# A third triple with epsilon in every norm's aggregate, and the same work queued in another order with finer waits

## The chip, the cores and the metric

One Trainium2 chip, all 8 of its cores. Each core runs the same program on its own 2 of the 16 batch rows, and no core speaks to another. The metric is the device time of the slowest core in microseconds, as the median over several executions. TensorE (PE in the profile) multiplies matrices, VectorE (DVE) and ScalarE (ACT) work on tiles, GpSimd (POOL) does likewise, and SyncE (SP) here only starts DMAs. Each engine works off its own list of instructions in order, and waits only on semaphores.

## What is computed

Two gated blocks over x of shape (16, 128, 128), with a text context of 77 rows. The reference, cut to its frame:

```python
x = x + tanh(g_xattn[0]) * L0_xattn(layernorm(x), ctx)   # top-32 attention, FiLM, s4d convolution, gelu MLP
x = x + tanh(g_ffn[0])   * L0_ffn(layernorm(x))          # 8 experts, top 2 of them weighted in
x = x + tanh(g_xattn[1]) * L1_xattn(layernorm(x), ctx)   # 16 heads of 8
x = x + tanh(g_ffn[1])   * L1_ffn(layernorm(x))          # 6 layers: windowed attention + gated MLP

def layernorm(x, g, b, eps=1e-05):
    m = x.mean(-1, keepdims=True)
    v = x.var(-1, keepdims=True)
    return (x - m) * jax.lax.rsqrt(v + eps) * g + b

for i in range(DEPTH):                                   # L1_ffn, DEPTH = 6
    x = attn_layer(shift_tokens(x), Wqkv[i], q_scale[i], k_scale[i], Wo[i]) + x
    x = ffn_layer(shift_tokens(x), ln_g[i], ln_b[i], W1[i], b1[i], W2[i], b2[i]) + x
```

All of it is fp32; only the constants of the attention band are bf16.

## The kernel before

A core holds its two batch rows in SBUF as X and XD, 128 tokens on the partitions by 128 features, for the whole run. It works in two parts.

**The first part** (L0_xattn, L0_ffn, L1_xattn) exists once for each batch row b, and the two are interleaved. Its steps carry these prefixes: `x0_` top-k attention with the FiLM (`x0_film_`); `step_`, `row_`, `wave_`, `kernel_` the s4d kernel, built once; `conv` its use in the frequency domain; `f0_` the MLP and the norm behind it; `route_` and `expert_` the eight experts; `x1_` the second cross attention, up to `x1_next_`, the norm that feeds the second part.

**The second part** is L1_ffn as 12 units: unit n is batch row n % 2 in layer n // 2. A unit projects queries and keys (`rows_of`), squares and sums them (`squared`, `squares_summed`), turns them (`multiplied`, `turned`), finds the inverse norms (`norms_inverted`, `norms_spread`, `queries_normed`, `keys_normed`), scores, takes maxima, exponentials (`exps`), sums, scales (`probs`), transposes (`probs_turned`), multiplies with the values (`outputs`, `projected`), adds the residual (`attended`), and runs the gated MLP behind a norm (`shifted`, `moments_out`, `root_of_variance`, `normed`, `normed_turned`, `gate_up`, `linear_up`, `down`). Unit n's scores run while unit n - 1's MLP does.

**A norm** is split over two engines. VectorE takes the statistics (bn_stats, which leaves two triples of count, mean and sum of squared deviations), aggregates them to mean and variance, and adds epsilon (`moments`, L155 to L162; in the units `moments_out`, L1910). GpSimd raises to the power -0.5 (`root`, L168; `root_of_variance`, L657). VectorE subtracts and multiplies (`centre`, L174; `normed`, L1852). There are 14 norms in the first part and one in each of the 12 units.

**The order of the work** is written out by hand: each engine's block defines its steps as small functions, and below them lists the calls, one after the other; what is listed first runs first, and a step that waits holds everything behind it on its engine. Only units 3 or 4 to 8 or 9 are loops. In the lists a name is followed by its batch row, unit or expert: `expert_up(0, 3)` is expert 3 for batch row 0.

**Fillers.** `array_kept_busy(stage, n)` (L821) puts n matmuls of zeros into TensorE's list; nothing reads them. The clock of TensorE is granted by the chip in two levels.

**ScalarE's function tables** are loaded by hand at chosen places (`exp_table`, `gelu_table`), since going from one function to another needs a load.

**GpSimd** also makes the rotary tables of the six layers, `layer_tables(l, x)` (L616); those of layer 0 wait until the first part has left the memory that they take (`P1v`, the last `x0_values_film`).

A step's semaphore counts up in the order of names given to `steps(...)`; `S.at(name, n)` is the count at which step `name` of round n is done. So the order in that list must be that of the calls.

## Time and profile before

| | us |
|---|---|
| median of 3 runs | 434.16 (432.16 to 435.45) |
| the profiled execution's own time | 434.16 |
| its span on the slowest core (core 7) | 432.4 |
| spans of cores 0 to 7 | 428.7, 430.6, 431.3, 432.1, 428.8, 429.8, 430.5, 432.4 |
| VectorE instructions | 739 |

From the page of core 7, busy time with its share of the span, and the busy share of 40 equal slices of 10.8 us in tenths, with the granted clock of TensorE (PEclk, tenths of full) below:

```profile
PE 352.7 (82%) x4058; PEld 286.6 (66%) x4058; DVE 283.2 (66%) x739; ACT 263.2 (61%) x830; POOL 173.2 (40%) x187
PE   0363966688798668999989999999999899989996
DVE  3997876644545945758575767676767575757652
ACT  5874102275853325495958686777768686858572
PEclk9996555999989988999999999999999999999999
```

Read it from left to right: the first four slices are loads, the s4d kernel's waves and ScalarE's phases; slices 5 to 15 are the rest of the first part; then the pattern of the units repeats every two slices until the last unit, which has nothing beside it.

### The profile page before, as it was taken

The numbers are of one execution on the slowest core, as the hardware profiler recorded it, in microseconds if no ns is written. First come the engines' busy times: TensorE is split into PE (matmuls) and PEld (weight loads), VectorE is DVE, ScalarE is ACT, GpSimd is POOL, SyncE is SP. The second block draws the span as 40 slices with busy tenths as digits, with TensorE's granted clock in tenths as the row PEclk, the third lists the DMA queues.
The fourth block names the chain that finished last, engine by engine and source line by source line (L and its number), as shares of the span: only waits on it lengthen the run. The fifth ranks groups of instructions, "written<-read, shape, count | busy, mean of one in ns | idle before, by whom it ended". The sixth has DMA issues, their size and how long they took to land.

```text
span 432.4 us, 10245 instructions; the slowest of 8 cores (428.7 to 432.4 us)
## 1 busy us (share of the span) xinstructions
PE 352.7 (82%) x4058; PEld 286.6 (66%) x4058; DVE 283.2 (66%) x739; ACT 263.2 (61%) x830; POOL 173.2 (40%) x187
## 2 busy tenths in 40 slices
PE   0363966688798668999989999999999899989996
PEld 0222844688597447677777777676868686868786
DVE  3997876644545945758575767676767575757652
ACT  5874102275853325495958686777768686858572
POOL 1304012314072712725872728273735353624400
PEclk9996555999989988999999999999999999999999
DMA  6999100000004200000160007000700070000000
GB/s 141 277 288 346 42 1 2 0 0 2 2 1 161 92 0 2 2 3 2 33 219 2 2 2 251 2 2 2 251 2 3 2 249 3 2 2 2 2 9 6
DMA packets 4324, 26.00 MB, mean 60 GB/s; under 512 B 971, under 2 KB 2100, under 8 KB 3252
## 3 DMA queue, kind: packets, MB, share of 16 engines
q1 hardware_dynamic: 4276, 25.34, 18.1%
q8 instruction: 32, 0.52, 0.5%
q14 instruction: 16, 0.13, 0.1%
HBM read 25.21 MB, written 0.13 MB: 59 GB/s over the span
## 4 chain that ended last, share of the span: by engine, by line
ACT 32%; PE 29%; DVE 7%; issue 3%; POOL 1%; POOLq 0%; ACTq 0%; DVEq 0%
ACT arena L1394 15%; PE pC L1071 5%; PE pD L1116 5%; PE pD L1125 5%; ACT L1366 4%; ACT L1377 3%; ACT arena L1388 3%; PE pC L1080 3%; ACT gate L1373 2%; ACT arena L1356 2%; PE pAB L933 2%; PE pAB L1103 2%; PE pAB L1092 2%; DVE arena L1810 1%; ACT xnT L1362 1%
## 5 line engine op out<-in xcount | busy, mean ns | idle before, releaser
L650 POOL TENSOR_TENSOR arena<-arena,rsum 128x512 f32<-128x512 f32 x44 | 45.6, 1040 | 96.7 <-DVE rsum L1886 96.5
L1394 ACT ACTIVATE arena<-pAB,nm 128x128 f32<-128x128 f32 x192 | 68.8, 408 | 0.1
L644 POOL TENSOR_TENSOR arena<-arena 128x512 f32<-128x512 f32 x48 | 60.0, 1270 | 15.5 <-DVE arena L1810 15.5
L1872 DVE TENSOR_REDUCE nm<-pAB 128x4 f32<-128x512 f32 x48 | 31.3, 681 | 33.6 <-PE pAB L1024 33.6
L1394 ACT ACTIVATION_READ_ACCUMULATOR arena<-pAB,nm 128x1 f32 x192 | 47.9, 249 | 0.0
L1356 ACT COPY arena<-pC 128x512 f32<-128x512 f32 x24 | 13.8, 589 | 36.9 <-PE pC L1071 36.9
L1810 DVE TENSOR_TENSOR arena<-pC,tables 128x1024 f32<-128x1024 f32 x26 | 30.8, 1219 | 4.9 <-ACT arena L1388 4.9
L1103 PE MATMUL pAB<-ident_sb,arena 128*128 128x128 f32 x192 | 28.2, 278 | 2.6 <-POOL arena L650 1.6
L1810 DVE TENSOR_TENSOR arena<-pD,tables 128x1024 f32<-128x1024 f32 x22 | 25.9, 1219 | 4.0 <-ACT arena L1388 4.0
L1402 ACT COPY arena<-pAB 128x512 f32<-128x512 f32 x46 | 26.2, 689 | 1.9 <-PE pAB L1103 1.1
L1065 PE MATMUL pC<-xsT,WL 128*128 128x128 f32 x208 | 26.0, 277 | 0.8 <-ACT xsT L1382 0.8
L1024 PE MATMUL pAB<-arena 32*128 32x128 f32 x768 | 26.1, 286 | 0.0
L1024 PEld LDWEIGHTS pAB<-arena 32*128 32x128 f32 x768 | 23.8, 196 | 2.9 <-issue 2.9
L1065 PEld LDWEIGHTS pC<-xsT,WL 128*128 128x128 f32 x208 | 24.4, 192 | 2.1 <-issue 1.2
L1103 PEld LDWEIGHTS pAB<-ident_sb,arena 128*128 128x128 f32 x192 | 21.3, 141 | 6.2 <-POOL arena L650 4.3
L1116 PE MATMUL pD<-arena 128*64 128x128 f32 x384 | 24.9, 277 | 0.2
L1543 ACT ACTIVATE arena<-pD,CO 128x128 f32<-128x128 f32 x64 | 18.0, 370 | 11.4 <-PE pAB L933 6.7
L1071 PE MATMUL pC<-WL,xsT 128*128 128x512 f32 x48 | 24.2, 621 | 0.7 <-DVE rnT L1832 0.7
L1125 PE MATMUL pD<-WL,arena 128*128 128x128 f32 x192 | 24.6, 281 | 0.0
L1377 ACT ACT_TABLE_LOAD x18 | 23.1, 1283 | 1.0 <-PEq L2637 0.7
L1125 PEld LDWEIGHTS pD<-WL,arena 128*128 128x128 f32 x192 | 22.3, 191 | 2.1 <-issue 1.7
L1116 PEld LDWEIGHTS pD<-arena 128*64 128x64 f32 x384 | 20.9, 136 | 4.0 <-ACT arena L1402 1.7
(330 smaller groups left out, 848.0 us busy)
## 6 DMA issues: line engine op xcount, KB each, us to landing
WL<-w_l SPq DMA_DIRECT2D x6, 2624.0 KB, 11.9
arena<-mw SPq DMA_DIRECT2D x1, 2048.0 KB, 16.8
WL<-mw SPq DMA_DIRECT2D x1, 2048.0 KB, 22.3
W<-w SPq DMA_DIRECT2D x1, 972.0 KB
R<-r SPq DMA_DIRECT2D x1, 840.0 KB, 9.0
W<-w SPq DMA_DIRECT2D x1, 568.0 KB, 10.4
rope_sb<-rope SPq DMA_DIRECT2D x1, 384.0 KB
B<-l_b SPq DMA_DIRECT2D x1, 384.0 KB
```

Source lines behind the costliest of these rows:

```text
L644: pool.tensor_tensor(r[:, 4 * x + 1 + half, :], r[:, 4 * x + 1 + half, :], r[:, 4 * x + 3 * (1 - half), :], ALU.add).then_inc(done[f"{name ...
L650: pool.tensor_tensor(prob[:, in_group(g), :], prob[:, in_group(g), :], rsum[:, in_group(g)].unsqueeze(2).to_broadcast([T, 4, T]), ALU.mult ...
L1024: ins = pe.matmul(group(g)[:, 128 * c:128 * c + 128], r[at, 1 + half, c, :], r[at, 5 + half, c, :], start=False, stop=(c == 3 and half == ...
L1065: ins = pe.matmul(rows(n, name)[:, 128 * c:128 * c + 128], weight(n, W_QKV + x * INNER + 512 * half + 128 * c, 128), xsT[:], start=True, s ...
L1071: pe.matmul(bank[f"v{j}"], xsT[:], weight(n, W_QKV + 2 * INNER + 512 * j, 512), start=True, stop=True).then_inc(done[f"v{j}"], 1)
L1103: ins = pe.transpose(group(g)[:, 128 * i:128 * i + 128], prob[:, 4 * g + i, :], ident[:])
L1116: ins = pe.matmul(bank[f"O{j}"][o:o + E, at:at + T], v[:, n % 2, E * h:E * h + E], probT[:, h, :], start=True, stop=True)
L1125: ins = pe.matmul(bank["y"], oT[:, c, :], weight(n, W_O + D * c, D), start=(c == 0), stop=(c == 7))
L1377: act.activation(warm[:, n:n + 1], zeros[:, 0:1], ACT.Exp)
L1394: ins = act.activation(prob[:, h, :], group(g)[:, 128 * (h % 4):128 * (h % 4) + 128], ACT.Exp, bias=nm[:, h:h + 1], accum_out=psums[:, h:h ...
L1810: dve.tensor_tensor(out_, src, tab, ALU.mult).then_inc(done[f"{name}m{b}"], 1)
L1872: dve.tensor_reduce(nm[:, in_group(g)], chunks(group(g)), AX.X, ALU.max, negate=True).then_inc(done[f"neg{g}"], 1)
```

## The change

Five things change together.

1. **Epsilon.** All eight norm buffers become rows of one tile, `norms`, of 12 numbers each: two triples from bn_stats, a third triple that GpSimd sets once (count 0, mean 0, deviations T x EPS), then mean, variance and root. The aggregate reads three triples, and its variance comes out with epsilon added. The separate addition goes, and GpSimd's root waits for the aggregate. Two memsets are added to GpSimd's start, and `x0_in` waits for all six.
2. **The order of the first part** on all four engines.
3. **The order of units 0 to 3 and 9 to 11.** The loops between have the same order as before; unit 3 leaves GpSimd's loop to be written out.
4. **Waits.** `scores` waits for the queries in units 0 to 2 and 10 as well as 11; `norms_spread(0)` waits for both value copies of unit 0; `next_residual(9)` waits for a value copy.
5. **Fillers.** 30 matmuls of zeros in the lists become 15.

The diff, cut to its core (in the lists the parts that the working below speaks of):

```diff
     body([(t - s, t - s) if 0 <= t - s < count else None for s in range(depth)])
 
 
-NORM = ["stats", "aggr", "eps", "xn"]
+NORM = ["stats", "aggr", "xn"]
+
+MEAN, ROOT, N_ALL = 9, 11, 12
 
 
 def normalise(dve, S, G, n, out, x, N):
@@ -154,24 +156,21 @@
 
 def moments(dve, S, G, n, x, N):
 
-    stats, mv, vv = N[:, 0:6], N[:, 6:8], N[:, 8:9]
-    dve.bn_stats(stats, x).then_inc(S.sem, S.step("stats"))
+    dve.bn_stats(N[:, 0:6], x).then_inc(S.sem, S.step("stats"))
     dve.wait_ge(S.sem, S.at("stats", n))
-    dve.bn_aggr(mv, stats).then_inc(S.sem, S.step("aggr"))
-    dve.wait_ge(S.sem, S.at("aggr", n))
-    dve.tensor_scalar(vv, mv[:, 1:2], EPS, None, ALU.add).then_inc(S.sem, S.step("eps"))
+    dve.bn_aggr(N[:, MEAN:MEAN + 2], N[:, 0:9]).then_inc(S.sem, S.step("aggr"))
 
 
 def root(pool, S, G, n, N, half):
 
-    pool.wait_ge(S.sem, S.at("eps", n))
-    pool.tensor_tensor(N[:, 9:10], N[:, 8:9], half, ALU.pow).then_inc(G.sem, G.step("root"))
+    pool.wait_ge(S.sem, S.at("aggr", n))
+    pool.tensor_tensor(N[:, ROOT:ROOT + 1], N[:, MEAN + 1:MEAN + 2], half, ALU.pow).then_inc(G.sem, G.step("root"))
 
 
 def centre(dve, S, G, n, out, x, N):
 
     dve.wait_ge(G.sem, G.at("root", n))
-    dve.tensor_scalar(out, x, N[:, 6:7], N[:, 9:10], ALU.subtract, ALU.mult).then_inc(S.sem, S.step("xn"))
+    dve.tensor_scalar(out, x, N[:, MEAN:MEAN + 1], N[:, ROOT:ROOT + 1], ALU.subtract, ALU.mult).then_inc(S.sem, S.step("xn"))
 
 
...
         CB = sb("CB", [T, B, NE])
-        N1, N2, N3a, N3c, N4a, N5a, N5e = (sb(name, [T, 11]) for name in ("N1", "N2", "N_f0", "N_f0_out", "N_moe", "N_x1", "N_x1_out"))
+        norms = sb("norms", [T, 8, N_ALL])
+        N1, N2, N3a, N3c, N4a, N5a, N5e, NU = (norms[:, i, :] for i in range(8))
 
         def w0(name, n=None, k=128):
...
-            pool.wait_ge(s_zero, 4)
+            pool.memset(norms[:, :, 6:8], 0.0).then_inc(s_zero, 1)
+            pool.memset(norms[:, :, 8:9], T * EPS).then_inc(s_zero, 1)
+            pool.wait_ge(s_zero, 6)
             def x0_root(b):
 
...
@@ -667,8 +667,9 @@
             x0_root(0)
             wave_turned()
             x0_root(1)
+            row_sines()
+            layer_tables(0, 0)
             x0_film_root(0)
-            row_sines()
             x0_film_affine(0)
             x0_film_out(0)
             f0_root(0)
...
             f0_affine(1)
+            context_spread(0)
             f0_out_root(1)
-            context_spread(0)
             f0_out_affine(1)
+            layer_tables(0, 1)
             route_root(1)
             x1_root(0)
             x1_probs(0)
-            layer_tables(0, 0)
             context_spread(1)
-            layer_tables(0, 1)
+            layer_tables(1, 0)
+            layer_tables(1, 1)
             x1_out_root(0)
             x1_root(1)
             turned(0, 0, 0)
-            layer_tables(1, 0)
-            layer_tables(1, 1)
+            turned(0, 0, 1)
             turned(0, 1, 1)
             x1_probs(1)
-            turned(0, 0, 1)
             turned(0, 1, 0)
             x1_out_root(1)
...
             turned(11, 1, 0)
+            turned(11, 0, 0)
             turned(11, 1, 1)
             root_of_variance(10)
-            turned(11, 0, 0)
             attended_kept(10)
+            root_of_variance(11)
             attended_kept(11)
-            root_of_variance(11)
 
         @block.tensor
         def _(pe):
...
                 pe.wait_ge(done["kn"], n + 1)
-                if n == UNITS - 1:
+                if n < 3 or n >= UNITS - B:
                     pe.wait_ge(done["qn"], n + 1)
                 for w in range(4):
                     for g in range(4):
...
                 if n == 0:
                     pe.wait_ge(A5o.sem, A5o.at("pT", B - 1))
+                    pe.wait_ge(done["vo0"], 1)
+                    pe.wait_ge(done["vo1"], 1)
                 for name, heads in (("qr", query_heads), ("kr", key_heads)):
                     for c in range(4):
                         if n:
...
             x0_keys(0)
-            x0_values(0)
+            x0_queries(0)
+            x0_scores(0)
             x0_values_film(0)
             x0_values(1)
-            x0_queries(0)
-            x0_scores(0)
-            x0_values_film(1)
-            array_kept_busy(0, 2)
             x0_turned(1)
+            array_kept_busy(0, 1)
             x0_keys(1)
-            array_kept_busy(0, 1)
             x0_queries(1)
-            array_kept_busy(0, 2)
             kernel_rows()
             x0_scores(1)
+            x0_values_film(1)
+            array_kept_busy(1, 2)
             x0_mean_turned(0)
             array_kept_busy(1, 1)
             kernel_placed()
             x0_film(0)
             kernel_transformed()
             conv_forward(0)
-            array_kept_busy(1, 2)
             conv_back(0)
             x0_mean_turned(1)
-            array_kept_busy(1, 2)
             x0_film(1)
             array_kept_busy(1, 2)
             f0_turned(0)
-            array_kept_busy(1, 1)
+            array_kept_busy(1, 2)
             f0_up(0)
             f0_down(0)
             conv_forward(1)
-            array_kept_busy(1, 7)
             conv_back(1)
-            array_kept_busy(1, 4)
+            array_kept_busy(1, 3)
             route_turned(0)
             context(0)
+            route_logits(0)
             expert_up(0, 0)
-            route_logits(0)
             expert_up(0, 1)
             f0_turned(1)
             expert_up(0, 2)
+            route_weights_turned(0)
             f0_up(1)
             expert_down(0, 0)
-            route_weights_turned(0)
-            expert_up(0, 3)
             route_bias(0)
             f0_down(1)
             expert_down(0, 1)
+            expert_up(0, 3)
+            expert_down(0, 2)
             expert_up(0, 4)
-            expert_down(0, 2)
+            expert_down(0, 3)
             expert_up(0, 5)
-            expert_down(0, 3)
-            context(1)
             expert_down(0, 4)
             expert_up(0, 6)
             expert_down(0, 5)
+            route_turned(1)
             expert_up(0, 7)
             expert_down(0, 6)
-            route_turned(1)
             expert_down(0, 7)
             expert_up(1, 0)
             route_logits(1)
             expert_up(1, 1)
-            expert_up(1, 2)
+            context(1)
             x1_turned(0)
             x1_queries(0)
             expert_down(1, 0)
             x1_scores(0)
+            expert_up(1, 2)
             route_weights_turned(1)
             route_bias(1)
             expert_up(1, 3)
+            expert_up(1, 4)
             expert_down(1, 1)
-            array_kept_busy(2, 1)
-            expert_up(1, 4)
             expert_down(1, 2)
             expert_up(1, 5)
-            expert_up(1, 6)
+            x1_probs_turned(0, 1)
             expert_down(1, 3)
-            x1_probs_turned(0, 1)
             x1_probs_turned(0, 0)
             expert_down(1, 4)
             x1_outputs(0)
+            expert_up(1, 6)
+            x1_projected(0)
             expert_down(1, 5)
-            x1_projected(0)
             expert_up(1, 7)
             expert_down(1, 6)
-            array_kept_busy(2, 1)
             expert_down(1, 7)
-            array_kept_busy(2, 1)
             next_turned(0)
             rows_of(0, 0, 0)
...
+            array_kept_busy(2, 3)
             x1_probs_turned(1, 1)
             x1_probs_turned(1, 0)
             values(0, 1)
-            norms_spread(0)
             x1_outputs(1)
             x1_projected(1)
+            norms_spread(0)
             scores(0)
             next_turned(1)
             rows_of(1, 0, 0)
...
             exp_table(0)
             step_sizes()
             row_phases()
+            magnitude()
             wave_phases()
-            magnitude()
+            row_phases_turned()
+            step_phases_turned()
+            x0_values_out(0)
             x0_turned_out(0)
-            step_phases_turned()
-            row_phases_turned()
-            x0_values_out(0)
-            x0_values_film_out(0)
             exp_table(13)
             row_magnitudes()
             x0_queries_out(0)
             wave_magnitudes()
-            x0_values_out(1)
-            x0_values_film_out(1)
+            x0_values_film_out(0)
             x0_scores_out(0)
             wave_phases_turned()
             x0_turned_out(1)
             exp_table(14)
             x0_exp(0)
             x0_queries_out(1)
+            x0_values_out(1)
             x0_scores_out(1)
             x0_mean_out(0)
+            x0_values_film_out(1)
             x0_exp(1)
             conv_out(0)
...
-            expert_gelu(0, 0)
             exp_table(12)
             route_exp(0)
+            gelu_table(13)
+            expert_gelu(0, 0)
             f0_turned_out(1)
-            gelu_table(13)
             expert_gelu(0, 1)
+            context_out(0)
             route_weights_out(0)
             f0_gelu(1)
             expert_gelu(0, 2)
             expert_gelu(0, 3)
             expert_gelu(0, 4)
-            context_out(0)
             expert_gelu(0, 5)
+            expert_gelu(0, 6)
+            route_turned_out(1)
+            expert_gelu(0, 7)
+            expert_gelu(1, 0)
+            expert_gelu(1, 1)
+            x1_turned_out(0)
             context_out(1)
-            expert_gelu(0, 6)
-            expert_gelu(0, 7)
-            route_turned_out(1)
...
+            values_out(11, 0)
             probs_turned_out(10, 3)
             attended_out(10, 0)
             attended_out(10, 1)
             normed_out(10)
-            values_out(11, 1)
             gelu_table(10)
             gelus(10)
-            values_out(11, 0)
+            values_out(11, 1)
             exp_table(11)
...
             def moments_out(n):
 
                 dve.wait_ge(done["sh"], n + 1)
-                dve.bn_stats(stats[:, 0:6], bank["sh"]).then_inc(dve_own.sem, dve_own.step("done"))
+                dve.bn_stats(NU[:, 0:6], bank["sh"]).then_inc(dve_own.sem, dve_own.step("done"))
                 dve.wait_ge(dve_own.sem, dve_own.turn)
-                dve.bn_aggr(mv[:, 0:2], stats[:, 0:6]).then_inc(dve_own.sem, dve_own.step("done"))
-                dve.wait_ge(dve_own.sem, dve_own.turn)
-                dve.tensor_scalar(mv[:, 2:3], mv[:, 1:2], EPS, None, ALU.add).then_inc(done["norm"], 1)
+                dve.bn_aggr(NU[:, MEAN:MEAN + 2], NU[:, 0:9]).then_inc(done["norm"], 1)
 
             def ran(name, ins):
 
...
                 dve.wait_ge(s_x, 16)
+                dve.wait_ge(s_zero, 6)
                 moments(dve, V1a, N1a, b, X[:, b, :], N1)
 
             def x0_centre(b):
...
@@ -2283,22 +2288,22 @@
 
             step_phases()
             step_turns()
+            inverse_of_a()
             x0_in(0)
-            inverse_of_a()
+            row_turns()
+            wave_whole()
             x0_centre(0)
-            row_turns()
-            x0_film_in(0)
-            wave_whole()
             numerators()
             masks()
-            x0_keys_spread(0)
             input_factors()
             row_factors()
+            x0_keys_spread(0)
             row_cosines()
             x0_in(1)
+            x0_top(0, 0)
+            x0_film_in(0)
+            x0_top(0, 1)
             x0_centre(1)
-            x0_top(0, 0)
-            x0_top(0, 1)
             rows_summed()
             wave_powers()
             x0_top(0, 2)
...
@@ -2309,19 +2314,19 @@
             kernel_rows_out()
             x0_top(1, 0)
             x0_top(1, 1)
+            x0_top(1, 2)
             kernel_placed_out()
             x0_film_centre(0)
             x0_film_biased(0)
-            x0_top(1, 2)
             x0_top(1, 3)
+            kernel_transformed_out()
             x0_filmed(0)
-            kernel_transformed_out()
             bands()
             x0_maximum_off(1)
             conv(0)
-            x0_film_in(1)
             x0_weights(1)
             f0_in(0)
+            x0_film_in(1)
             f0_centre(0)
             x0_film_centre(1)
             x0_film_biased(1)
...
             route_in(0)
             route_centre(0)
             f0_in(1)
-            f0_centre(1)
             route_top(0)
             route_weights(0)
+            f0_centre(1)
             route_acc(0)
             expert_acc(0, 0)
             expert_acc(0, 1)
             f0_down_in(1)
             expert_acc(0, 2)
+            f0_down_centre(1)
             expert_acc(0, 3)
-            expert_acc(0, 4)
-            f0_down_centre(1)
-            expert_acc(0, 5)
             f0_out(1)
             route_in(1)
+            expert_acc(0, 4)
+            route_centre(1)
+            expert_acc(0, 5)
             expert_acc(0, 6)
-            route_centre(1)
             expert_acc(0, 7)
             x1_in(0)
+            x1_centre(0)
             route_top(1)
-            x1_centre(0)
             route_weights(1)
             x1_softmax_in(0)
             route_acc(1)
```

## Rows read from the trace of the kernel before

**Rows 1.** Busy time by stretch, core 7: start:end length, engines (instructions), granted clock.

```profile
42.00:66.00 24.00, 18.90 (x293) 15.57 (x293) 19.79 (x98) 1.66 (x5) 2.00 (x4) 0.50 0.09 34
66.00:84.00 18.00, 11.29 (x64) 9.26 (x64) 11.63 (x42) 3.58 (x10) 5.76 (x12) 0.78 0.00 1
...
84.00:135.00 51.00, 44.63 (x360) 40.15 (x360) 24.94 (x83) 32.21 (x96) 16.78 (x18) 0.97 0.00 1
...
190.00:388.00 198.00, 184.24 (x2397) 148.63 (x2393) 134.97 (x304) 145.50 (x475) 105.06 (x106) 1.00 0.16 56
```

**Rows 2.** The chain that ended last, first exponentials of a unit: start us, us, what.

```profile
167.30 1.51 ACT arena L1394 x8
...
189.60 1.40 ACT arena L1394 x8
...
234.02 1.40 ACT arena L1394 x8
...
388.13 2.80 ACT arena L1394 x16
...
411.08 2.81 ACT arena L1394 x16
```

**Rows 3.** Single lines, the units' epsilon and the fillers: duration ns min/median/max.

```profile
L1917 DVE TENSOR_SCALAR mv<-mv x12: 153/153/154, 182.2 to 424.2; 128x1 f32<-128x1 f32 x12
...
L830 PE MATMUL pAB<-zeros x48: 275/275/422, 51.9 to 143.6; 128*128 128x128 f32 x48
```

**Rows 4.** Timeline of a steady unit's norm: start us, us, engine, line, operation.

```profile
271.08 1.98 PE L1071 MATMUL pC<-WL,xsT 128*128 128x512 f32 x4
...
272.42 0.40 DVE L1855 TENSOR_SCALAR xn<-pD,mv 128x128 f32<-128x128 f32 x1
```

**Rows 5.** Timeline, 30 to 66 us: values_film, kernel_placed, and conv(0)'s first.

```profile
30.00 1.99 PE L819 MATMUL pD<-W,tables 128*77 128x512 f32 x2 [1.92 <-ACT tables L1434]
...
52.50 3.78 PE L857 MATMUL pAB<-tables,W 16*128 16x128 f32 x16
...
65.36 0.28 DVE L2130 TENSOR_TENSOR arena<-pC,KF 128x128 f32<-128x128 f32 x1
```

**Rows 6.** Timeline, 66 to 73 us: x0_film_in(1) and f0_centre(0) on VectorE.

```profile
66.81 0.29 DVE L158 BATCH_NORM_STATS2 N<-XD 128x6 f32<-128x128 f32 x1
67.13 0.18 DVE L160 BATCH_NORM_AGGREGATE N<-N 128x2 f32<-128x6 f32 x1
67.34 0.15 DVE L162 TENSOR_SCALAR N<-N 128x1 f32<-128x1 f32 x1
...
72.29 0.35 DVE L174 TENSOR_SCALAR arena<-arena,N_f 128x128 f32<-128x128 f32 x1 [0.66 <-POOL N_f L168]
```

**Rows 7.** Timeline, 98 to 110 us: context_spread(0), f0_down_centre(1), x1_turned(0).

```profile
98.48 2.27 POOL L610 TENSOR_TENSOR arena<-arena,W 128x1232 f32<-128x1232 f32 x1 [1.09 <-ACT arena L1552]
...
100.67 1.40 DVE L174 TENSOR_SCALAR arena<-arena,N_f_out 128x128 f32<-128x128 f32 x1
...
109.80 0.27 PE L948 MATMUL pAB<-ident_sb,arena 128*128 128x128 f32 x1
```

**Rows 8.** Timeline of TensorE: expert_down(1, 1), expert_down(1, 7), next_turned(0).

```profile
117.96 1.86 PE L933 MATMUL pAB<-WL,arena 128*128 128x128 f32 x8 [1.27 <-DVE XD L2228]
...
133.69 1.13 PE L933 MATMUL pAB<-WL,arena 128*128 128x128 f32 x8 [0.31 <-DVE XD L2228]
...
134.98 0.32 PE L1033 MATMUL pC<-ident_sb,XD 128*64 128x128 f32 x1
```

**Rows 9.** Timeline of TensorE on core 2: f0_up(0).

```profile
74.45 2.08 PE L889 MATMUL pAB<-arena,W 128*128 128x128 f32 x8
```

**Rows 10.** Timeline, 155 to 163 us: norms_spread(0), then scores(0)'s first.

```profile
155.67 2.08 PE L1094 MATMUL pC<-rnT,query_heads_sb 128*128 128x128 f32 x8 [2.06 <-ACT arena L1572]
...
162.51 0.66 PE L1017 MATMUL pAB<-band_sb,identb_sb 32*32 32x512 bf16 x16 [1.28 <-DVE X L2273]
```

**Rows 11.** Timeline, unit 10's end: values_out(11, 0) on ScalarE.

```profile
408.97 0.59 ACT L1356 COPY arena<-pC 128x512 f32<-128x512 f32 x1
```

196 lines of the change are left out of this document (101 added, 95 removed).

## The prediction

> **What bounds the kernel now.** I read the page's slices first, then busy times and clock by stretch, then the chain of work that ended last, then the timeline around each edit. The span is 432.4 us and the profiled execution's own time 434.16, so 1.8 us lie around the span; 434.16 is also the median of the three runs shown. The kernel has two parts. From 190 us on the granted clock is full and no engine is the sole bound: TensorE is busy 184.24 us of 198 [rows 1]. The chain alternates there between ScalarE (softmax exponentials, copies) and TensorE, and its first piece of exponentials comes at 167.30, 189.60 and 234.02 and, seven units later, at 388.13 (22.02 us a unit), then at 411.08 (22.95) [rows 2]. The first part, up to 163 us, is one dependent story for two batches with changing bounds: from 42 to 66 us VectorE (19.79 of 24 us busy) beside a TensorE at the lower clock level, 0.50; from 66 to 84 us a chain of small steps with nothing full (TensorE 11.29, VectorE 11.63 of 18); from 84 to 135 us TensorE (44.63 of 51 us), fed by ScalarE's gelus [rows 1]. What an edit is worth depends on which of these it lies in.
>
> **Epsilon inside the aggregate.** One 0.153 us operation [rows 3] goes from each of 26 norms (14 in the first part, 12 in the units). With the gap around it such a step takes 0.21 us (from the aggregate's start at 67.13 to its own at 67.34 [rows 6]). The aggregate reads 9 numbers in place of 6. No row shows that form; it costs between 0 and, were it to grow with the elements, 0.18 x 9/6 - 0.18 = 0.09 us more [rows 6]. I take 0, since 6 elements cost nearly what a 1-element operation does, and leave 26 x 0.09 = 2.3 us, most of it covered, for the range's upper end. In units 1 to 10 the saving is covered: the normed rows are ready at 272.42 + 0.40 = 272.82, and TensorE, in order, has its value matmuls from 271.08 to 273.06 in front of their transpose [rows 4]. I count 0 there, and 0.2 where nothing covers it: in unit 11's tail and in the f0, f0_out and route norms of batch 0 (in batch 1 and in x1 it is in the sums below).
>
> **42 to 66 us.** On TensorE, x0_values_film(1) moves from in front of kernel_rows to behind x0_scores(1), ahead of x0_mean_turned(0) and kernel_placed; at the lower level it takes 1.99 us, and kernel_placed, 3.78 us, starts at 52.50 [rows 5]. A call of two fillers (four passes of 0.42 us, overlapped [rows 3]) comes in the same place: kernel_placed starts some 2.3 us later. On VectorE, x0_top(1, 2) moves ahead of kernel_placed_out and fills most of that wait, and x0_filmed(0) now stands behind kernel_transformed_out. With VectorE's order written down item by item, conv(0) comes at 66.35 in place of 65.36 [rows 5]: +1.0 us. The chain ahead of it I find unmoved: x0_film_root(0) leaves POOL's path in front of the row sines while x0_film_in(0) enters VectorE's. I take 0 for it; its bounds are -0.66 and +0.66, one wait for a root [rows 6]. layer_tables(0, 0), which now makes POOL wait for x0_values_film(1), holds x0_film_root(0) behind it, and x0_film_centre(0) is due only after kernel_placed: covered, with some 2 us to spare.
>
> **66 to 84 us.** f0_centre(0) lies 72.29 - 66.81 = 5.48 us behind the statistics of x0_film_in(1) [rows 6]. These (0.29, 0.18 and 0.15 us, with their gaps 0.6) go behind f0_in(0), where they cover POOL's root, and one epsilon goes too: -0.75. Two more norms of batch 0 (f0_out, route) lose their epsilon on a bare chain: -0.4.
>
> **84 to 135 us.** The old kernel has x1_turned(0) at 109.80. The worst stall on the way: f0_down_centre(1) comes only at 100.67 and takes 1.40 us where its kind takes 0.35, because POOL has context_spread(0), from 98.48, ahead of and beside it [rows 6, 7]. In the new order ScalarE's context_out(0) comes three gelus earlier, context_spread(0) is over before f0_out_root(1), and f0_down_centre(1) stands before expert_acc(0, 3). The price is a later expert_gelu(0, 0), now behind both table loads, of which it used to precede the pair. Writing the four queues down with the old durations, aligned at route_turned(0), puts x1_turned(0) at 107.9: -1.9. From there TensorE loses three one-filler calls, expert_up(1, 4) and context(1) fill the wait for x1_softmax_in(0), and x1_probs_out(0) and x1_outputs(0) come one gelu earlier; next_turned(0), at 134.98 [rows 8], comes another 2.2 earlier. These two terms are the least certain: between 0 (each hole filled opens one behind it) and -6.4, all of TensorE's 51 - 44.63 idle time [rows 1]. I take -4.1.
>
> The Trainium skill bears on that stall (GPSIMD Engine Reference, Key points): GpSimd shares its SBUF interfaces with VectorE, and they contend when VectorE runs in a two-port mode or with two SBUF inputs. The trace agrees, with the 1.40 us above. By the rule the sum stays as it is, and the layer tables, moved on POOL beside other VectorE work, could bring a like delay of 1 us elsewhere.
>
> **135 to 163 us.** norms_spread(0), two groups of eight from 155.67, waits for x1_probs_out(1) on ScalarE behind both value copies; the scores start at 162.51, behind x1_out(1) [rows 10]. Now x1_outputs(1) and x1_projected(1) go first, and x1_out(1) fills VectorE's wait for the spread norms. The new wait for queries_normed(0) asks for work that stood in front of the scores anyway, and vo0 and vo1 are met by then. Scores start 0.8 us earlier.
>
> **The units.** Units 0 to 2 take 22.3, 22.2 and 22.2 us against 22.02 [rows 2]: at most 0.7 to win, I take 0.3. In units 10 and 11 values_out(11, 1) leaves the stretch between normed_out(10) and the gelu table (0.59 us, by its sister's row [rows 11]) and the tail's epsilon goes: -0.8, less than the 22.95 - 22.02 that this unit loses plus 0.2.
>
> **Fillers and clock.** The calls to array_kept_busy go from 30 matmuls to 15. The clock is at the lower level from 42 to 66 us and averages 0.78 up to 84 [rows 1]. On core 2 the eight f0_up matmuls took 2.08 us at 74.45 [rows 9]; at the higher level such a group takes 1.13, and 1.86 at 117.96, after a stretch with little on TensorE [rows 8]. So a group at the lower level costs 0.7 to 0.9 us more. Fewer fillers between 66 and 84 us make core 2's late rise likely on all cores, two groups or so; part is repaid if the group at 117.96 stays fast. Bounds: +3.5, four groups, and -3.0 (the two groups of 2.08 at 155.67 in 1.13, -1.9, and a quarter off the 4.8 us from 162.51 to the exponentials at 167.30, -1.1). I take +1.0.
>
> **Sum:** 1.0 - 0.75 - 0.4 - 1.9 - 2.2 - 0.8 - 0.3 - 0.8 + 1.0 = -5.15, so 434.16 - 5.15 = 429.0 us.
>
> **Rivals.** *Holes move on* (32%): the queues from 84 to 135 us open a new wait for each one closed, and the 4.1 us are not had. For it: ScalarE's sequence of table load, x1_exp, table load, gelu stands as it was. Then -5.15 + 4.1 = -1.05 us, 433.1. *The clock falls well* (14%): the denser stretch from 147 us on keeps the higher level, another -3.0: 426.0. *The clock stays low* (12%), the other side: with 3 fillers behind conv_back(1) in place of 11 around it, TensorE reaches the experts at the lower level and stays there. It decides once more than 6 groups of eight beyond my two run low (5.15 / 0.85); eleven give +9.3: 438.3, and longer ones more. Against it: core 2, where the clock rose late, ends before core 7 (431.3 and 432.4), and TensorE is 44.63/51 busy there.
>
> The Trainium skill speaks for this last rival (TensorE: Matmul & The Clock Gate, Part 1): the throttled state is the default, and activity releases it. The slow group at 117.96 agrees with it.
>
> **How the numbers follow.** The forecast case has 42%, its own range 427 to 431.5. The whole range is 424.5 (*the clock falls well*, with 1.5 from the bounds of the 84 to 135 us terms) to 436 (*holes move on*, with the dearer aggregate). About 1%, 4.3 us, is what a measurement of this kernel can tell from no change. Below 429.8 lie three quarters of the forecast case and all of *the clock falls well*: 46%. *The clock stays low*, which starts near 438, gives slower its 12%. The remaining 42% are within 1%.
>
> **What would show it.** VectorE's count falls by 26, with no 128x1 addition behind an aggregate; conv(0) starts near 66.4; f0_centre(0) 0.75 us closer behind it; x1_turned(0) near 107.8 and next_turned(0) near 131.5; first exponentials of unit 0 near 163; units at 22.0; unit 10 to 11 at 22.3. The forecast is wrong if groups of eight from 84 us on take 1.8 to 2.1 us, if TensorE idles over 7 us from 84 us to next_turned(0), or if an added wait ends last in the units.

## The result, and the profile after

The changed kernel takes 429.37 us (median of 4 runs, 428.15 to 430.34) against 433.77 of the kernel before, run beside it: a ratio of 0.9874, interval [0.9841, 0.9907]. The forecast was 429.0. Executions in which one die ran some per cent longer at a lower granted clock are left out of every ratio: two of the four of units03_old (442.48 and 447.87 us) and one of the ten of eps_alone (448.52). The profiled execution took 429.43 with a span of 427.2 us on core 5, where the kernel before had 432.4 on core 7.

Busy time by stretch on core 5, to be laid beside [rows 1]; the columns are the busy time and count of PE, PEld, DVE, ACT and POOL, then the granted clock, DMA share and GB/s:

```profile
42.00:66.00 24.00, 20.41 (x294) 15.95 (x291) 18.80 (x93) 2.01 (x7) 4.35 (x7) 1.00 0.06 23
66.00:84.00 18.00, 9.93 (x43) 8.00 (x43) 11.27 (x38) 3.95 (x11) 5.71 (x12) 0.97 0.00 1
84.00:135.00 51.00, 44.86 (x376) 41.12 (x376) 24.53 (x83) 32.74 (x98) 19.21 (x22) 0.98 0.02 4
190.00:388.00 198.00, 184.02 (x2399) 148.42 (x2398) 134.65 (x297) 144.50 (x470) 100.15 (x102) 1.00 0.16 56
```

Nothing here looks faster, since the gain is not less work but earlier starts. The timeline of core 5 shows them, at the places of [rows 5 to 8] and [rows 10]:

```profile
66.11 0.29 DVE L2135 TENSOR_TENSOR arena<-pC,KF 128x128 f32<-128x128 f32 x1 [0.26 <-PE pC L881]
...
71.05 0.29 DVE L159 BATCH_NORM_STATS2 norms<-arena 128x6 f32<-128x128 f32 x1
71.38 0.20 DVE L161 BATCH_NORM_AGGREGATE norms<-norms 128x2 f32<-128x9 f32 x1
72.25 0.35 DVE L173 TENSOR_SCALAR arena<-arena,norms 128x128 f32<-128x128 f32 x1 [0.27 <-POOL norms L167]
...
84.86 0.42 PE L913 MATMUL pAB<-ident_sb,arena 128*128 128x128 f32 x1
92.13 2.27 POOL L610 TENSOR_TENSOR arena<-arena,W 128x1232 f32<-128x1232 f32 x1 [2.06 <-ACT arena L1558]
97.85 0.35 DVE L173 TENSOR_SCALAR arena<-arena,norms 128x128 f32<-128x128 f32 x1
108.83 0.33 PE L959 MATMUL pAB<-ident_sb,arena 128*128 128x128 f32 x1
132.41 0.32 PE L1044 MATMUL pC<-ident_sb,XD 128*64 128x128 f32 x1
153.10 1.06 PE L1107 MATMUL pC<-rnT,query_heads_sb 128*128 128x128 f32 x8
157.71 0.44 PE L1028 MATMUL pAB<-band_sb,identb_sb 32*32 32x512 bf16 x16 [2.67 <-DVE arena L1846]
```

conv(0) is 0.75 us later than before (65.36), f0_centre(0) follows it after 6.14 us in place of 6.93, context_spread(0), which is two operations of POOL (the second from 94.36 to 95.64), is over before the f0_out norm of batch 1 (its statistics follow at 96.67), so that f0_down_centre(1) takes 0.35 us in place of 1.40 [rows 7], x1_turned(0) is 0.97 earlier, next_turned(0) 2.57, scores(0) 4.80. VectorE has 713 instructions, 26 fewer. The chain of waits gives the exponentials of the units:

```profile
162.54 3.51 ACT arena L1400 x19
...
184.50 1.40 ACT arena L1400 x8
...
207.11 2.79 ACT arena L1400 x16
...
229.71 1.39 ACT arena L1400 x8
```

Against [rows 2] unit 0 begins 4.76 us earlier, but unit 3 (229.71, before 234.02) only 4.31: units 1 and 2 now take 22.6 us each. Below, the pitch of a unit is the time from its first exponentials to the next unit's.

The slowest core alone is a poor witness. In the table every column is the mean over the eight cores of one profiled execution; the first and the last are a time from the start, those between are distances from one start to the next (f0_up(0), route_turned(0), x1_turned(0), next_turned(0) and scores(0) are starts on TensorE, the first exponentials on ScalarE). All kernels of the experiments below are in it.

| kernel | conv(0) | to f0_up(0) | to route_ turned(0) | to x1_ turned(0) | to next_ turned(0) | to scores(0) | to first exp. | first exp. at |
|---|---|---|---|---|---|---|---|---|
| before | 65.29 | 9.17 | 10.18 | 25.86 | 24.12 | 26.30 | 4.59 | 165.51 |
| after | 64.21 | 8.80 | 10.19 | 24.13 | 23.58 | 25.31 | 4.56 | 160.78 |
| eps_alone | 65.18 | 8.91 | 9.54 | 25.75 | 24.84 | 26.94 | 4.83 | 165.99 |
| order_alone | 65.08 | 8.82 | 10.57 | 24.25 | 23.41 | 25.30 | 4.65 | 162.08 |
| units03_old | 64.51 | 8.82 | 10.12 | 24.19 | 23.59 | 25.31 | 4.49 | 161.03 |
| last_old | 64.62 | 8.81 | 10.09 | 24.03 | 23.58 | 25.31 | 4.65 | 161.09 |
| stall_back | 64.18 | 8.82 | 10.22 | 26.39 | 23.58 | 25.51 | 3.43 | 162.13 |
| norms_early | 64.59 | 8.81 | 10.12 | 24.12 | 23.59 | 27.72 | 5.22 | 164.17 |
| fillers_back | 63.94 | 8.59 | 9.43 | 24.17 | 23.59 | 25.30 | 4.95 | 159.97 |
| fillers_gone | 64.59 | 8.35 | 10.94 | 24.16 | 23.58 | 25.31 | 4.62 | 161.55 |
| mid_old | 64.57 | 8.82 | 10.13 | 25.33 | 25.31 | 25.31 | 4.69 | 164.16 |
| warm_early | 64.41 | 8.78 | 9.97 | 24.25 | 23.60 | 25.41 | 4.68 | 161.10 |
| best_a | 65.15 | 8.82 | 10.31 | 24.59 | 23.85 | 25.31 | 4.54 | 162.57 |
| best_b | 63.43 | 8.58 | 9.40 | 24.17 | 23.58 | 25.31 | 4.91 | 159.38 |

conv(0) is 1.08 us earlier on the mean, though 0.75 later on core 5. The timelines of core 0 and of core 5, in this order, say why:

```profile
54.51 2.37 PE L868 MATMUL pAB<-tables,W 16*128 16x128 f32 x16
56.81 1.12 PE L852 MATMUL pD<-tables 77*128 77x512 f32 x2
```

```profile
54.57 3.78 PE L868 MATMUL pAB<-tables,W 16*128 16x128 f32 x16
58.27 2.08 PE L852 MATMUL pD<-tables 77*128 77x512 f32 x2
```

kernel_placed starts at one time on both. On six cores the clock goes to its higher level inside it, and conv(0) comes at 63.4 to 63.8; on cores 5 and 7 it does not, and conv(0) comes at 66.1. Before, core 0 has 3.78 and 2.08 for the two groups like core 5 here, and conv(0) is at 65.2 to 65.4 on all eight. The two late cores end last, at 427.2 and 427.1 us; the others end at 424.6 to 426.1.

### The profile page after: what moved, and what is told of

The parts are those of the page before. It is cut to its first block, busy times and chain, and to the rows that moved or that the text cites. A ratio compares the mean times of both kernels' runs of the same rounds, so it can differ in the third digit from the quotient of the medians.

```text
span 427.2 us, 10162 instructions; the slowest of 8 cores (424.6 to 427.2 us)
## 1 busy us (share of the span) xinstructions
PE 346.3 (81%) x4028; PEld 282.9 (66%) x4028; DVE 279.2 (65%) x713; ACT 263.6 (62%) x830; POOL 173.4 (41%) x189
## 4 chain that ended last, share of the span: by engine, by line
PE 46%; ACT 32%; DVE 12%; issue 7%; POOL 1%; DMA 1%; SPq 0%; POOLq 0%; DVEq 0%; ACTq 0%
ACT arena L1400 11%; PE pD L1129 5%; PE pD L1138 5%; PE pC L1082 5%; ACT L1383 3%; ACT L1372 3%; ACT arena L1394 3%; PE pAB L944 3%; PE pC L1091 2%; PE pAB L1116 2%; PE pD L936 2%; PE pC L1076 2%; PE pC L859 2%; ACT gate L1379 2%; PE pAB L1105 2%
## 5 line engine op out<-in xcount | busy, mean ns | idle before, releaser
L1400 ACT ACTIVATION_READ_ACCUMULATOR arena<-pAB,nm 128x1 f32 x192 | 46.3, 241 | 0.0
L167 POOL TENSOR_TENSOR norms<-norms,minus_half 128x1 f32<-128x1 f32 x14 | 8.0, 573 | 53.9 <-DVE norms L161 53.9
L623 POOL TENSOR_SCALAR tables<-rope_sb,LC 128x256 f32<-128x256 f32 x24 | 21.9, 923 | 15.4 <-PE pD L830 15.4
L1082 PE MATMUL pC<-WL,xsT 128*128 128x512 f32 x48 | 25.1, 640 | 0.4 <-DVE rnT L1838 0.4
L1129 PE MATMUL pD<-arena 128*64 128x128 f32 x384 | 24.9, 277 | 0.4 <-issue 0.2
L1383 ACT ACT_TABLE_LOAD x18 | 23.1, 1283 | 1.0 <-PEq L2642 0.7
```

The costliest lines, as they stand in the source:

```text
L1082: pe.matmul(bank[f"v{j}"], xsT[:], weight(n, W_QKV + 2 * INNER + 512 * j, 512), start=True, stop=True).then_inc(done[f"v{j}"], 1)
L1129: ins = pe.matmul(bank[f"O{j}"][o:o + E, at:at + T], v[:, n % 2, E * h:E * h + E], probT[:, h, :], start=True, stop=True)
L1383: act.activation(warm[:, n:n + 1], zeros[:, 0:1], ACT.Exp)
L1400: ins = act.activation(prob[:, h, :], group(g)[:, 128 * (h % 4):128 * (h % 4) + 128], ACT.Exp, bias=nm[:, h:h + 1], accum_out=psums[:, h:h ...
```

## The experiments

Ratios are to the kernel before, run on the same chip; up to four kernels share one set of its runs.

**The two halves.** eps_alone is the kernel before with the new norms only; order_alone the changed kernel with the old norms.

```diff
-    dve.bn_aggr(mv, stats).then_inc(S.sem, S.step("aggr"))
-    dve.wait_ge(S.sem, S.at("aggr", n))
-    dve.tensor_scalar(vv, mv[:, 1:2], EPS, None, ALU.add).then_inc(S.sem, S.step("eps"))
+    dve.bn_aggr(N[:, MEAN:MEAN + 2], N[:, 0:9]).then_inc(S.sem, S.step("aggr"))
```

> The kernel before with the epsilon edits alone (third triple of constants in each aggregate, 26 additions gone), every order and wait as before. Theory: the addition is bare only in the norms of the first part and in the tail, so the time falls by 0.8 to 1.5 us, to about 432.6, and the unit pitch of 22.02 stays. Rival (the addition is on the path in every unit too): the pitch falls by 0.15 and the time by 3 us or more. Rival (all of it covered): within 0.3 us of before. VectorE's count falls by 26 in all three.

> The changed kernel with the old norms (epsilon added by an operation of its own), all new orders and waits kept. Theory: the changed kernel plus 0.8 to 1.5 us, about 430.5, with the first exponentials of unit 0 about 1 us later and the units unchanged. Rival (epsilon and order depend on each other, since the new order is tight against the shorter norms): plus 2.5 us or more. Rival (epsilon worth nothing): the changed kernel's time within 0.3.

eps_alone: 434.64 us, ratio 0.9989 [0.9973, 1.0005]: by the interval between 1.2 us less and 0.2 us more, where I expected 0.8 to 1.5 less. A small gain is not excluded, and none is shown. The table shows that the edit did its work and that it was given back: x1_turned(0) is 1.12 us earlier than before (109.38 against 110.50, the sums of the columns), but the next two columns are 0.72 and 0.64 longer. There five cores of eight take 25.1 to 26.3 us from x1_turned(0) to next_turned(0), where three took 24.9 to 25.2 before. order_alone: 431.10, ratio 0.9908 [0.9873, 0.9944], so the order alone brings 3.7 of the 4.4 us or so. In the column to route_turned(0), which holds the two bare epsilons of batch 0, it has 10.57 against 10.19. The unit with the late value copy, 10 to 11, takes 22.94 us before, 22.76 in eps_alone, 22.12 in order_alone and 22.03 with both. So the epsilon was not covered in unit 10: with the old order it costs 0.18 us there, where the prediction counted 0.

**The units.** units03_old puts back the orders of units 0 to 3 on VectorE, ScalarE and POOL and takes the wait for the queries out of scores(1) and scores(2); last_old puts back the orders of units 9 to 11 on all engines and takes out the wait for a value copy in next_residual(9). Neither separates an order from its wait. One of the moves of units03_old:

```diff
...
-            exps(2, 1)
             exps(2, 2)
             x_out_turned(3)
+            exps(2, 1)
...
```

> The changed kernel with the orders of units 0 to 3 on VectorE, ScalarE and POOL put back; first part and last units new. Theory: the new order of units 1 and 2 costs (22.61 and 22.60 us a unit against 22.2 before), since x_out_turned(3) stands behind two groups of exponentials in place of one and the statistics of the unit come 0.6 us later; so with the old order units 0 to 3 take 0.4 to 0.8 us less and the time is 0.4 to 0.8 below the changed kernel, about 428.8. Rival (the early units are slow because the first part now ends earlier for unit 0 than for what unit 1 and 2 need from batch 1 or from the layer tables): the same pitch of 22.6 and the same time as the changed kernel. The queue of the first part ends the same.

> The changed kernel with the orders of units 9 to 11 put back (and the wait for vo1 in unit 9 gone); all else new. Theory: unit 10 to 11 takes 22.9 again in place of 22.03, unit 9 to 10 22.04 in place of 22.23, the tail 0.1 more: 0.7 to 0.9 us slower than the changed kernel, about 430.2. Rival (unit 10's 22.95 came from the late first part or from the epsilon and not from values_out(11, 1)): within 0.3 of the changed kernel.

units03_old took 428.91 and 430.55 us, too few for a ratio. On six of the eight cores the pitches of units 0, 1 and 2 are 22.2, 22.0 and 22.4 us as before (the prediction's 22.3, 22.2 and 22.2 split a stretch of the chain evenly), in place of 21.9, 22.6 and 22.6: the new order, with its waits, costs 0.5 us net there. That x_out_turned(3) stands behind a second group of exponentials (2.74 us behind the first one, where it was 1.37) was not tried alone. last_old: 431.06, ratio 0.9902 [0.9875, 0.9928]. Its units 9 and 10 take 22.02 and 22.76 us in place of 22.34 and 22.03: the new order wins 0.4 and not 0.7 to 0.9, because unit 9 loses a third of a microsecond (best_a below separates it). ScalarE's timeline of the changed kernel shows the loss, two value copies in one row between the last gelu and the table load, where there was one:

```profile
380.73 0.87 ACT L1379 ACTIVATE gate<-pD,LC 128x128 f32<-128x128 f32 x3
381.48 1.08 ACT L1362 COPY arena<-pC 128x512 f32<-128x512 f32 x2
382.58 1.28 ACT L1383 ACT_TABLE_LOAD   x1
```

**The stall.** stall_back moves one line.

```diff
-            context_spread(0)
             f0_out_root(1)
+            context_spread(0)
             f0_out_affine(1)
```

> The changed kernel with one line moved: on POOL, context_spread(0) stands behind f0_out_root(1) again. Theory (the 1.9 us between route_turned(0) and x1_turned(0) came from this stall): context_spread(0) starts after the root, near 97.9 us on core 5's scale, f0_out_affine(1) waits some 3 us for it, f0_down_centre(1) or expert_acc beside it is slowed from 0.35 to over 1 us, and route_turned(0) to x1_turned(0) grows from 24.13 us (mean over the cores) by 1.2 to 1.9, to about 25.7, as in the kernel before (25.86). Rival (the gain came from the other moves, context(1) and the expert order on TensorE): 24.1 to 24.5, the stall is absorbed. The time follows, plus 1.2 to 1.9 or nothing.

432.42 us, ratio 0.9943 [0.9922, 0.9964]. route_turned(0) to x1_turned(0) takes 26.39 us, 2.26 more: a little more than expected. On core 4, POOL first and then VectorE:

```profile
97.82 2.27 POOL L610 TENSOR_TENSOR arena<-arena,W 128x1232 f32<-128x1232 f32 x1
...
97.89 2.28 DVE L173 TENSOR_SCALAR arena<-arena,norms 128x128 f32<-128x128 f32 x1
100.09 0.34 DVE L2233 SCALAR_TENSOR_TENSOR XD<-pAB,CB,XD 128x128 f32<-128x128 f32 x1
102.20 0.56 DVE L2179 SCALAR_TENSOR_TENSOR X<-arena,tg,X 128x128 f32<-128x128 f32 x1 [1.77 <-POOL arena L601]
```

VectorE's operation of 0.35 us starts 0.07 behind POOL's and ends when that ends; then f0_out(1) waits 1.77 us more for the affine behind context_spread(0). In the kernel before it was the second POOL operation of context_spread(0) that stood beside f0_down_centre(1) (100.67, 1.40 us [rows 7]), and one VectorE operation inside the first was not held at all. Core 7:

```profile
98.73 0.35 DVE L2228 SCALAR_TENSOR_TENSOR XD<-pAB,CB,XD 128x128 f32<-128x128 f32 x1 [1.44 <-PE pAB L933]
...
100.71 1.27 POOL L612 TENSOR_TENSOR arena<-arena,W 77x512 f32<-77x512 f32 x1
```

The first exponentials take back 1.1 us of it (3.43 in place of 4.56 in the last column), so the mean start of unit 0 is 1.35 later. The time rose by more, 3.0 us above the changed kernel, for on the two slowest cores (2 and 4) the way from next_turned(0) to the first exponentials of unit 1 takes 53.2 us in place of 50.4 on the others; there the six passes of zeros ahead of x1_probs_turned(1, 1) take 1.49 us, on core 0 0.83: the clock had fallen.

**The spread norms.** norms_early puts norms_spread(0) back in front of x1_outputs(1) and x1_projected(1) on TensorE, and leaves VectorE's order.

```diff
             values(0, 1)
+            norms_spread(0)
             x1_outputs(1)
             x1_projected(1)
-            norms_spread(0)
```

> The changed kernel with norms_spread(0) back in front of x1_outputs(1) and x1_projected(1) on TensorE. Theory (the order was worth 0.6 us, the rest of the 2.2 us won between norms_spread(0) and scores(0) was the clock's level): from the first group of norms_spread(0) to scores(0) 5.2 us where the changed kernel has 4.62 on each core, norms_spread(0) itself unmoved or a little earlier, first exponentials 0.3 to 0.6 later. Rival (the clock follows the order): some cores show 6.8 us, as cores 3 and 7 of the kernel before do, and lose 2.2.

432.78 us, ratio 0.9965 [0.9934, 0.9996]: neither case, but 2.4 us worse at scores(0) on every core (27.72 against 25.31, 7.70 from the spread norms to the scores). VectorE, core 7:

```profile
154.29 0.29 DVE L2276 TENSOR_TENSOR arena<-pAB,R 128x128 f32<-128x128 f32 x1 [5.21 <-PE pAB L996]
...
155.44 1.26 DVE L1855 SCALAR_TENSOR_TENSOR arena<-pC,arena 128x512 f32<-128x512 f32 x2
156.62 1.28 DVE L1846 SCALAR_TENSOR_TENSOR arena<-pC,arena 128x512 f32<-128x512 f32 x2
```

The norms are spread by 152.4, but x1_out(1), ahead of both multiplications in the new order of VectorE, now waits for x1_projected(1). The two orders belong together, and half of this pair is worse than either whole. Taken whole, it takes six cores of the kernel before 5.21 us from the start of norms_spread(0) to the scores, and all cores of the changed kernel and of order_alone 4.62: 0.6 won by the new order. Both sides put back together was not run.

**The fillers.** Between conv_forward(0) and route_turned(0) the kernel before has 18 fillers, the changed one 7, fillers_back 18 again and fillers_gone none.

```diff
...
             conv_forward(1)
+            array_kept_busy(1, 7)
             conv_back(1)
-            array_kept_busy(1, 3)
+            array_kept_busy(1, 4)
             route_turned(0)
```

> The changed kernel with the fillers between conv_forward(0) and route_turned(0) as they were before: 18 in place of 7. Theory A (fillers only stand in front of dependent work there): each costs 0.11 to 0.21 us where TensorE's queue is the late one, route_turned(0) comes 0 to 0.8 us later after f0_up(0) (10.19 us on the mean of the changed kernel), nothing is won. Theory B (they hold the clock up): the eight f0_up and the first groups after route_turned(0) run at the higher level on all cores, 0.7 to 0.9 us less for each group that ran low, and route_turned(0) to x1_turned(0) shrinks by up to 1 us. The time: A plus 0 to 0.8, B minus 0.5 to 1.5.

> The changed kernel without any of the 7 fillers between conv_forward(0) and route_turned(0). Theory A (as in fillers_back): up to 0.5 us earlier at route_turned(0), where three fillers at the lower level stand in front of it (1.49 us at 83.58 on core 5 with those of the call before), and the time 0 to 0.5 us less. Theory B (the rival of the prediction, the clock stays low): TensorE reaches the experts at the lower level on some or all cores, each group of eight there costs 0.7 to 0.9 us more, and the time rises by 1 to 5 us.

From conv(0) to route_turned(0) it is 18.02 us with 18 fillers, 18.99 with 7 and 19.29 with none (sums of two columns). f0_up(0) and f0_down(0) on core 0, of fillers_back and then of fillers_gone:

```profile
71.96 1.16 PE L900 MATMUL pAB<-arena,W 128*128 128x128 f32 x8
74.51 1.16 PE L907 MATMUL pC<-W,arena 128*128 128x128 f32 x8 [1.39 <-ACT arena L1529]
...
80.00 1.06 PE L841 MATMUL pAB<-zeros 128*128 128x128 f32 x8
```

```profile
71.78 2.08 PE L900 MATMUL pAB<-arena,W 128*128 128x128 f32 x8 [0.35 <-ACT arena L1517]
75.09 2.07 PE L907 MATMUL pC<-W,arena 128*128 128x128 f32 x8 [1.23 <-ACT arena L1523]
```

Theory B holds up to route_turned(0): fillers pay for themselves by the clock. It ends there: with none at all route_turned(0) to x1_turned(0) still takes 24.16 us on the mean, so the experts do not stay at the lower level. The mean of fillers_back, 24.17, hides that six cores take 23.76 us and two, cores 1 and 2, take 25.39. The f0_up of batch 1 on core 0 and on core 1 of fillers_back:

```profile
87.46 1.06 PE L900 MATMUL pAB<-arena,W 128*128 128x128 f32 x8
```

```profile
91.67 1.91 PE L900 MATMUL pAB<-arena,W 128*128 128x128 f32 x8
```

So with all 18 fillers the clock still fell behind route_turned(0) on two cores. Later the pitch of unit 0 is 23.1 us on four cores in place of 21.9, where the changed kernel's profile has one such core (23.07). Most of what the fillers won is given back there: the spans average 425.3 us against 425.5 of the changed kernel, and the slowest core 428.3 against 427.1. The times: 430.19, ratio 0.9889 [0.9848, 0.9931] and 430.49, ratio 0.9915 [0.9890, 0.9940], neither below the changed kernel's.

**The middle of the first part.** mid_old undoes TensorE's fillings of the wait for x1_softmax_in(0).

```diff
...
             expert_up(1, 1)
-            context(1)
+            expert_up(1, 2)
             x1_turned(0)
...
-            expert_up(1, 4)
             expert_down(1, 1)
+            array_kept_busy(2, 1)
+            expert_up(1, 4)
```

> The changed kernel with TensorE's fillings of the wait for x1_softmax_in(0) undone: context(1) back behind expert_down(0, 3), expert_up(1, 2) in its place, expert_up(1, 4) behind expert_down(1, 1) with one filler ahead of it. In the kernel before, three of eight cores took 24.9 to 25.2 us from x1_turned(0) to next_turned(0) and five took 23.54; the changed kernel takes 23.58 on all. Theory (the denser order keeps the clock from falling there, it shortens nothing else): the undisturbed cores stay at 23.6 (23.4 to 23.8), and one or more cores show 24.9 or more. Rival (the order shortened the chain itself by the 2.2 us of the prediction): all cores at 24.5 or more. Rival (neither matters, other edits removed the fall): all cores at 23.6.

432.63 us, ratio 0.9955 [0.9927, 0.9983]. x1_turned(0) to next_turned(0) takes 24.2 us on the two best cores, over 25.5 on the others, so none stays at the 23.6 that I expected of undisturbed cores. On core 0:

```profile
118.61 2.04 PE L944 MATMUL pAB<-WL,arena 128*128 128x128 f32 x8 [0.97 <-DVE XD L2234]
120.87 1.92 PE L936 MATMUL pD<-arena 128*128 128x128 f32 x8
122.58 1.91 PE L944 MATMUL pAB<-WL,arena 128*128 128x128 f32 x8
124.29 1.26 PE L936 MATMUL pD<-arena 128*128 128x128 f32 x8
```

Behind two idle waits of about 1 us (1.08 in front of 116.07, 0.97 here) three groups of eight run at the lower level, 0.85 to 0.98 us each above the 1.06 of the same group later. In the changed kernel the group at this place takes 1.06. In the kernel before it takes 1.86 on core 7, a slow core [rows 8], and on core 0, one of the five that need 23.54 us:

```profile
117.99 1.13 PE L933 MATMUL pAB<-WL,arena 128*128 128x128 f32 x8 [1.28 <-DVE XD L2228]
```

On the best core of mid_old one such group (2.04) is left, and without it 24.17 - 0.98 = 23.2 would be no slower than 23.58; this is a subtraction, not a run. With the 23.54 of the five cores before it says that the new order here wins nothing but the clock. The moves ahead of x1_turned(0), context(1) back and expert_up(1, 2) in its place, cost another 1.2 us (25.33 against 24.13).

**Ahead of kernel_placed.** warm_early adds 24 fillers where TensorE is idle.

```diff
             x0_values(1)
+            array_kept_busy(0, 16)
             x0_turned(1)
...
             x0_queries(1)
+            array_kept_busy(0, 8)
             kernel_rows()
```

> The changed kernel with 24 more fillers where TensorE idles ahead of kernel_rows: 16 in the wait for x0_turned(1) (4.8 us idle from 33.5), 8 in the wait for the row factors (1.7 us idle from 40.0). The profiles so far show two kinds of core: on most the clock rises inside kernel_placed (2.37 us for its 16 matmuls, conv(0) 8.8 to 9.0 us behind its start), on one to three of the eight it stays low through it (3.78 us, conv(0) 11.5 behind), and such a core usually ends last. Theory A (what TensorE did before decides when it rises): with the idle stretches filled the rise comes earlier on all cores, kernel_rows' tail and kernel_placed run at the higher level, conv(0) stands 9.0 us or less behind kernel_placed on 8 of 8, and the time falls by 1 to 3 us. Theory B (the rise comes by chance of time and the fillers only push kernel_rows back): the two kinds stay, kernel_rows starts 0 to 0.5 us later, the time is the same or 0.5 more.

430.59 us, ratio 0.9896 [0.9859, 0.9933]. Theory A falls: three cores (0, 3, 4) still go through kernel_placed low. Core 0:

```profile
39.37 1.95 PE L841 MATMUL pC<-zeros 128*128 128x128 f32 x16
41.84 6.88 PE L859 MATMUL pC<-arena 128*16 128x8 f32 x256 [0.53 <-DVE arena L1931]
...
54.50 3.78 PE L868 MATMUL pAB<-tables,W 16*128 16x128 f32 x16
```

The 8 last fillers, 1.95 us for 16 passes, ran at the higher level, and still the groups at 54.50 and behind ran at the lower. More work 10 to 20 us ahead does not decide it; why a core goes one way or the other stays open.

**Put together.** best_a is the changed kernel with the old units 0 to 3 and with values_out(10, 1) in front of normed_out(9); best_b adds the 18 fillers.

> The changed kernel with the orders of units 0 to 3 put back, and in unit 9 values_out(10, 1) on ScalarE in front of normed_out(9) again. Theory: the first removes 0.59 us (units 0 to 3 took 66.55 in units03_old and 67.14 in the changed kernel), the second 0.33 (unit 9 to 10 takes 22.35 there and 22.01 in last_old; both value copies stand between the last gelu and the table load, 1.08 us in place of 0.59). So first exponentials of unit 0 to unit 11: 242.3 us on each core in place of 243.6 (243.3 in units03_old), and the time 0.9 below the changed kernel, about 428.5. Rival (the wait for vo1 in unit 9 makes the 0.33, not the order on ScalarE): unit 9 to 10 stays at 22.35 and the time is 0.6 below.

> best_a (old orders of units 0 to 3, value copy of unit 9 back) with the 18 fillers of fillers_back between conv_forward(0) and route_turned(0). Theory: the two add, since they lie in different stretches: conv(0) to route_turned(0) takes 18.0 us on the mean of the cores (fillers_back) in place of 19.0 (the changed kernel), and first exponentials of unit 0 to unit 11 take 242.8 in place of 243.5. The time is 0.7 to 1.7 below the changed kernel's 429.4, about 428.2, ratio to the kernel before 0.981 to 0.986. Rival (the slowest of eight cores decides, and with eight cores there is nearly always one on which the clock rises late, before conv(0) or past route_turned(0)): the means improve as said, the time does not, and the ratio stays at 0.987 to 0.990.

best_a: 430.49, ratio 0.9879 [0.9837, 0.9921]. From unit 0's first exponentials to unit 11's it takes 242.6 to 242.8 us in place of 243.5 to 243.8 (one core 244.8). Units 9 and 10 together win 0.2 and not 0.33 (21.86 and 22.31 us), so the copy's saving in unit 9 is partly paid back in unit 10. The wait in next_residual(9) stands here as in the changed kernel, so the order on ScalarE made unit 9's loss, and that rival falls. best_b: 429.50, ratio 0.9877 [0.9842, 0.9913]. The first mean came as expected (17.98 us from conv(0) to route_turned(0)), the second in half (243.2 us from unit 0 to unit 11, with four cores at 242.6 to 242.8 and four at 243.5 to 243.7). The spans of its eight cores average 424.5 us over six runs against 425.5 over four of the changed kernel, and the time did not follow: the slowest core averages 427.6 against 427.1. The rival named for it holds, and by its second half: in this profile no core came late to conv(0), the slowest (2 and 3, 425.9 and 426.2 us) are the two that take 25.4 us from route_turned(0) to x1_turned(0), where the other six take 23.8. Neither version can be told from the changed kernel.

## Why the prediction was right, and where its steps were not

The total was right: 429.0 forecast, 429.4 measured. That it came so close is luck in part. On the slowest cores next_turned(0), units 0 to 3 and units 3 to 10 bring 1.6 us less than forecast, scores(0) brings 1.4 more through the clock, and conv(0), unit 10 and the tail 0.6 more. On the mean of the cores, where the span fell by 4.7 us, conv(0) comes 2.1 us earlier than forecast and next_turned(0) brings 1.7 less. The steps, on the slowest cores (7 before, 5 after) and on the means of the table:

- **conv(0) +1.0.** On core 5 +0.75, since kernel_placed moved by 2.07 and not 2.3: the chain ahead of it, which I had taken as unmoved within 0.66, came 0.5 earlier (kernel_rows at 41.82, before 42.31). But the price of the move was taken with the group at the lower level throughout; on six cores it now meets the higher level, and conv(0) is 1.6 to 1.9 us earlier. The term was right only on the cores that end last, and no run undoes this move alone.
- **f0_centre(0) -0.75, bare epsilons -0.4, fillers and clock +1.0.** f0_centre(0) -0.79; route_turned(0) 0.38 earlier than in order_alone; 18.99 - 18.02 = 0.97 lost to the missing fillers. All three terms stand. The aggregate of nine numbers takes 0.20 us for 0.18, inside my bound.
- **x1_turned(0) -1.9.** -1.79 on the slowest cores, -1.73 on the means. The cause was the stall (stall_back, 2.26) and also the moves of context(1) and expert_up(1, 2) (mid_old, 1.20), which the prediction did not credit; undone singly they cost more together than the whole step won, so the two prices do not add.
- **next_turned(0), "another 2.2 earlier": the step that failed.** I wrote down queues that close waits for x1_softmax_in(0). Five cores of the kernel before take 23.54 us here and the changed kernel 23.58: the order shortens nothing. What the slow cores had was groups at the lower level (24.9 to 25.2 us), and on core 7 against core 5 that made -1.60. The saving was real only where the clock had fallen.
- **scores(0) -0.8.** The order is worth 0.6 from norms_spread(0) on. Core 7 against core 5 shows 2.2 (6.84 against 4.62 us), and 1.6 of it is the clock: its two groups of eight took 2.08 us each [rows 10] and now take 1.06, and six cores of the kernel before had 5.21. This is the rival *the clock falls well* in part: I had priced it at -1.9 for these groups and given it 14%.
- **Units 0 to 3, -0.3: wrong sign.** +0.45 on the slowest cores. I read the pitch from the list of moved calls instead of writing the unit down; units03_old has it 0.5 better with the old order.
- **Units 10, 11 and the tail, -0.8.** Unit 10 to 11 gives -0.92, part of it from the epsilon that I had called covered there (0.18 with the old order, 0.09 with the new, 22.12 against 22.03), and the end behind its exponentials -0.2. But units 3 to 10 are 0.25 longer, mostly through the doubled value copy of unit 9, which I did not look for.

*Holes move on* would have kept 84 to 135 us as long as before; it fell with -1.79 at x1_turned(0), though for the second of its two terms it was right on the five cores with no fall of the clock. *The clock stays low* fell with fillers_gone. The rule of the Trainium skill cited for it (TensorE: Matmul & The Clock Gate, Part 1), that the throttled state is the default and activity releases it, agrees with mid_old and with fillers_back up to route_turned(0); in warm_early added activity changed nothing, and behind route_turned(0) two cores of fillers_back fell all the same. The Trainium skill's rule on the shared SBUF interfaces (GPSIMD Engine Reference, Key points) agrees with stall_back's 2.28 us; the delay elsewhere that I thought it could bring did not show beside the layer tables: on no core of the changed kernel is a VectorE operation there over 0.2 us longer than the shortest of its line. stall_back has one, f0_out(1), 0.56 us at 102.20 in place of 0.35.

## What to carry to other kernels

Before you price a reordering, split each stretch by core: where some cores take 23.5 us and others 25, the difference may be the clock's level, which the durations of like matmul groups show. Here an order that filled the idle waits in front of them won that and nothing else. With eight cores the slowest decides, so a saving on the mean can leave the time as it was; and follow a saving to the end, since the fillers' 1.0 us was mostly gone by unit 1. Move the two sides of a hand-over together, and write down every moved call, also in the units where "nothing" changes: 0.5 us was lost there unseen.
